# One row region per expert, three routing chunks and 135 items in a mixture-of-experts stage

**Profiler page.** One profiled execution on the slowest core, in us unless ns is written; L12 is line 12 of the kernel. 1 busy time (PEld: TensorE's weight loads), 2 busy tenths in 40 slices (PEclk: granted clock), 3 DMA queues, 4 the chain that ended last, 5 costly groups with the idle time before them and its releaser, 6 DMA issues.

```text
span 1476.0 us, 28238 instructions
## 1 busy us (share of the span) xinstructions
PE 1344.4 (91%) x7392; PEld 1094.5 (74%) x7393; DVE 779.9 (53%) x2093; ACT 527.4 (36%) x1125; POOL 637.7 (43%) x784
## 2 busy tenths in 40 slices
PE   7988991699677899999999999999899999999996
PEld 4544651588566788888888888888787777777775
DVE  3788657544232344444454444444566666666664
ACT  4655662223111232322322232323443443443441
POOL 3543771057877756303203205000564655555522
PEclk9999996799888999999999999999999999999998
DMA  8785662156666658534334324110343343343412
GB/s 271 231 269 189 208 190 94 36 159 225 203 211 208 206 178 248 167 121 142 96 96 135 99 96 124 57 50 26 76 120 81 104 117 82 98 118 81 103 40 57
DMA packets 157530, 199.80 MB, mean 135 GB/s; under 512 B 31664, under 2 KB 130480, under 8 KB 157488
## 3 DMA queue, kind: packets, MB, share of 16 engines
q0 software_dynamic: 42112, 101.74, 23.9%
q1 hardware_dynamic: 115376, 97.56, 21.5%
HBM read 130.56 MB, written 68.68 MB: 135 GB/s over the span
## 4 chain that ended last, share of the span: by engine, by line
PE 55%; POOL 4%; issue 3%; DVE 2%; ACT 2%; DMA 0%; DVEq 0%; ACTq 0%; POOLq 0%
PE bank L1084 30%; PE bank L1175 10%; PE bank L1161 5%; PE bank L1213 5%; PE bank L1108 3%; POOL work L718 2%; PE bank L1076 2%; ACT work L880 1%; ACT xg L905 1%; PE bank L1185 1%; DVE work L1645 1%; POOL rstd L560 1%; DMA w_hi<-in_w 0%; DVE work L1560 0%; PE bank L1199 0%
## 5 line engine op out<-in xcount | busy, mean ns | idle before, releaser
L849 ACT ACTIVATE hsT_hi<-bank 128x512 fp32r<-128x512 f32 x142 | 84.8, 598 | 427.4 <-PE bank L1108 427.4
L1585 DVE TENSOR_TENSOR work<-bank,work 128x512 f32<-128x512 f32 x142 | 98.2, 692 | 205.0 <-PE bank L1084 102.6
L1084 PE MATMUL bank<-w_hi,xsT_hi 128*128 x568 | 192.4, 420 | 0.0
L1175 PE MATMUL bank<-gw_sb,work 128*128 128x256 f32 x768 | 181.0, 386 | 0.9 <-ACT work L900 0.9
L1084 PE MATMUL bank<-w_lo,xsT_hi 128*128 x568 | 180.7, 400 | 0.0
L1084 PE MATMUL bank<-w_hi,xsT_lo 128*128 x568 | 177.7, 394 | 0.0
L1578 DVE TENSOR_TENSOR hsT_lo<-bank,hsT_hi 128x512 fp32r<-128x512 f32 x142 | 98.2, 692 | 132.3 <-ACT hsT_hi L849 132.3
L617 POOL DMA_DIRECT2D w_hi<-in_w x48 | 35.8, 763 | 304.7 <-PE bank L1084 304.4
L1175 PEld LDWEIGHTS bank<-gw_sb,work 128*128 128x128 f32 x768 | 141.4, 191 | 19.3 <-ACT work L900 1.1
L709 POOL DMA_INDIRECT work<-ys_dram,slot_now x128 | 125.0, 976 | 47.7 <-issue 34.1
L587 POOL DMA_INDIRECT xs_dram<-xg,slot_now x128 | 126.4, 987 | 38.6 <-issue 32.1
(11 more groups left out here) (165 smaller groups left out, 2336.6 us busy)
## 6 DMA issues: line engine op xcount, KB each, us to landing
work<-in_w POOLq DMA_DIRECT2D x48, 512.0 KB, 4.1
w_hi<-in_w POOLq DMA_DIRECT2D x48, 512.0 KB, 5.8
work<-xs_dram SPq DMA_DIRECT2D x142, 128.0 KB
ys_dram<-work SPq DMA_DIRECT2D x142, 128.0 KB
work<-in_x SPq DMA_DIRECT2D x16, 512.0 KB, 5.8
x_dram<-work SPq DMA_DIRECT2D x16, 512.0 KB, 3.1
n_dram<-work SPq DMA_DIRECT2D x16, 512.0 KB, 3.3
xg<-n_dram POOLq DMA_DIRECT2D x16, 512.0 KB, 4.9
```

What stands on the lines that cost most here:

```text
L1084: mm = pe.matmul(to, a[:, k * P:(k + 1) * P], w[:, ds(w_columns + k * n, n)], start=(a is hi and w is w_hi and k == 0), stop=(a is lo and ...
L1175: mm = pe.matmul(bank[2 + pair][:, j * D:(j + 1) * D], hT[:, 2 * pair + j, k], gw_sb[:, layer, k], start=(k == 0), stop=(k == KD - 1))
L1585: dve.tensor_tensor(h_sb[:, i.slot], bank[4 + i.slot][:, :], g_sb[:, i.slot], ALU.mult).then_inc(h_done, 1)
```

**Old kernel.**

| what | value |
|---|---|
| median of three runs | 1481.55 us (1480.24 to 1482.7) |
| the profiled execution: its time, its span | 1477.65 us, 1476.0 us |
| mean granted TensorE clock | 0.962 |
| TensorE matmuls, busy | 1344.4 us (91%) |
| VectorE busy | 779.9 us (53%) |
| GpSimd busy | 637.7 us (43%) |
| ScalarE busy | 527.4 us (36%) |
| DMA | 199.80 MB, mean 135 GB/s |

**Computes.**

```python
def _L0_ffn_ref(x, wg, bg, w1, w3, w2):        # E = 8 experts, H = 256, F = 512
    xt = x.reshape(-1, H)                      # 8192 tokens
    scores = softmax(xt @ wg + bg)
    routing_weights, selected_experts = _sparsemixer_eval(scores, E)   # two experts per token
    comb = sum_k routing_weights[:, k] * (selected_experts[:, k] == e)
    for e in range(E):
        h = gelu(xt @ w1[e]) * (xt @ w3[e])
        out = out + comb[:, e:e + 1] * (h @ w2[e])

x = x + _L0_gnn_ref(_layernorm(x), adj, nodemask, ...)     # attention
x = x + _L0_ffn_ref(_layernorm(x), ...)                    # feed-forward by experts
x = x + _L1_gnn_ref(_layernorm(x), adj, ...)               # graph convolution
x = x + _L1_ffn_ref(_layernorm(x), ...)
```

**Patch.**

- `xs_dram` becomes one buffer in which every expert has a fixed region of 65 tiles, so that a row's place needs only the running count of its expert, not the totals of all. `ys_dram` becomes one buffer too.
- Routing runs in three chunks of 6, 7 and 3 groups. Chunk 0 is routed in attention from group 7 on, chunk 1 in its groups 14 and 15 with the ranks right after, chunk 2 between the feed-forward's items 4 to 13.
- The first part has 41 items, all full tiles of chunk 0; its leftover rows go into the second part with those of chunks 1 and 2, and each expert is padded once. There are 135 items instead of 142.
- Tables tell which row an item starts at (`row_of`) and where a token's result lies in `ys_dram` (`y_slot`). SyncE reads the row into a register for each load, and stores the 8 padding tiles itself; the zero fill of the first part's buffer goes.
- GpSimd scatters 8, 6, 6, 6, 2 and 0 tiles before the weight loads of experts 2 to 7, where it scattered 0, 2, 2, 2, 2 and 2 groups of 4. Chunk 2's 12 tiles are scattered after those loads.
- The gathers of the first two groups of the third stage, and the sum, statistics and norm of its first group, come after the last item; before, the gathers came after the tenth weight load and the sum and statistics inside the feed-forward.

```diff
-FG = 5
+CHUNK_G = (6, 7, 3)
+CHUNK_T = tuple(GT * n for n in CHUNK_G)
+FG = CHUNK_G[0]
+REGION_T = TILES + 1
 MOST_PAD = E0 * (P - 1) // P
-PART_ITEMS = tuple(2 * t + MOST_PAD for t in PART_T)
-FI = PART_ITEMS[0]
-ITEMS = sum(PART_ITEMS)
+FI = 2 * CHUNK_T[0] - MOST_PAD
+ITEMS = 2 * TILES + MOST_PAD
+PART_ITEMS = (FI, ITEMS - FI)
+ROWS = (E0 * REGION_T + MOST_PAD) * P
...
-        GROUPS_BEFORE_LOAD = (0, 2, 2, 2, 2, 2)
-        ROUTE_AT = 6
-        X2_AT = FI + 41
+        TILES_BEFORE_LOAD = (8, 6, 6, 6, 2, 0)
+        ROUTE_AT = (7, 14)
...
-                if 3 <= g and ZERO_AT * (g - 3) < FI:
-                    zero_rows(0, ZERO_AT * (g - 3), min(ZERO_AT, FI - ZERO_AT * (g - 3)))
...
+            def rows_of(i):
+                return ds(sp.value_load(row_of[0:1, ds(i.n, 1)], min_val=0, max_val=ROWS - P), P)
...
+                sp.dma_start(xs[:, i.slot], xs_dram[rows_of(i), :]).then_inc(xs_in[i.slot], 16)
...
+            def pad():
+
+                for e in range(E0):
+                    row = sp.value_load(pad_i[0:1, e:e + 1], min_val=0, max_val=ROWS - P)
+                    sp.dma_start(xs_dram[ds(row, P), :], zero[:, :]).then_inc(padded, 16)
...
+            all_scattered(FG)
+            sp.wait_ge(tabled, 1)
...
+            looped(sp, 4, 24, stage_f)
+            sp.wait_ge(tabled, 2)
+            pad()
+            looped(sp, 24, FI - 1, stage_f)
+            straight(FI - 1, FI, stage_f)
+            all_scattered(GROUPS)
...
-                if g >= SCATTER_FROM and unit < GT * FG:
-                    scatter(unit // GT, unit % GT, 0)
+                for u in range(2 if g == SCATTER_FROM else 1 if g > SCATTER_FROM else 0):
+                    scatter(unit // GT, unit % GT)
                     unit += 1
-            assert unit == GT * FG
+            for unit in range(unit, GT * FG):
+                scatter(unit // GT, unit % GT)
             rsqrt_x1(GROUPS - 1)
...
+            unit = GT * FG
+            pool.wait_ge(routed, 2)
+            for q, tiles in zip(range(2, E0), TILES_BEFORE_LOAD):
+                for unit in range(unit, unit + tiles):
+                    scatter(unit // GT, unit % GT)
+                unit += 1 if tiles else 0
+                prepare(q, q, q % 2)
+            assert unit == CHUNK_T0[2]
+            pool.wait_ge(routed, 3)
+            for unit in range(unit, TILES):
+                scatter(unit // GT, unit % GT)
             for q in (E0, E0 + 1):
                 prepare(q, q - E0, q % 2)
...
-            for s in range(2):
-                pool.wait_ge(ys_out[s], 16 * ((FI + 1 - s) // 2))
-            for s in range(2):
-                pool.wait_ge(scattered[s], 2 * GT * 16 * GROUPS // 2)
-            for par in range(2):
-                gather_y(At(0, par), 0)
             with pool.Fori(E0 // 2 + 1, E0 - 1, 1) as h:
...
+            for s in range(2):
+                pool.wait_ge(scattered[s], 2 * GT * 16 * GROUPS // 2)
+                pool.wait_ge(ys_out[s], 16 * ((ITEMS + 1 - s) // 2))
+            pool.wait_ge(y_placed, 1)
+            for par in range(2):
+                gather_y(At(0, par))
             norm2(At(0, 0))
...
+            looped(pe, 12, FI - 1, stage_f(True, True, True))
+            pe.wait_ge(tabled, 2)
+            looped(pe, FI - 1, ITEMS - 1, stage_f(True, True, True))
...
+            def items(part):
+
+                n, at = PART_ITEMS[part], part * FI
+                past = tile_e[:, 0:n, :]
+                count = tile_f[:, 0:n]
+                step(dve.tensor_tensor(past, const_of("item", 1)[:, 0:n].unsqueeze(2).to_broadcast([1, n, E0]),
+                                       n_end[0:1, :].unsqueeze(1).to_broadcast([1, n, E0]), ALU.is_ge))
+                step(dve.tensor_reduce(count, past, AX.X, ALU.add))
...
+            def y_slots(first, last):
+
+                at = slot_f.rearrange("p t c -> p (t c)")
+                starts = y_from.rearrange("p e c -> p (e c)")
+                for k in range(first, last):
+                    step(dve.tensor_scalar(y_at[:, 1], at, starts[:, k:k + 1], y_add[:, k:k + 1], ALU.is_ge, ALU.mult))
+                    step(dve.tensor_tensor(y_at[:, 0], y_at[:, 0], y_at[:, 1], ALU.add))
...
+                for part in range(2):
+                    if g == ROUTE_AT[part]:
+                        route[part].logits()
+                        route[part].scores()
+                    elif g == ROUTE_AT[part] + 1:
+                        route[part].choice(1)
...
             sub_max(GROUPS - 1)
+            route[1].counts()
             prob(GROUPS - 1)
+            route[1].places()
             add_x1(GROUPS - 1)
             stats_x1(GROUPS - 1)
-            route1.logits()
-            route1.scores()
-            route1.softmax()
...
-            route1.tables()
+            route[1].slots()
             straight(0, 1, stage_f(True, False, False))
             straight(1, 2, stage_f(True, True, False))
             straight(2, 4, stage_f(True, True, True))
-            looped(dve, 4, X2_AT, stage_f(True, True, True))
-
-
+            route[2].logits()
+            straight(4, 5, stage_f(True, True, True))
+            route[2].scores()
...
+            straight(13, 14, stage_f(True, True, True))
+            second_counts()
+            straight(14, 15, stage_f(True, True, True))
+            items(1)
+            straight(15, 16, stage_f(True, True, True))
+            y_offsets()
+            for k in range(4):
+                straight(16 + k, 17 + k, stage_f(True, True, True))
+                y_slots(4 * k, 4 * k + 4)
+            looped(dve, 20, ITEMS - 1, stage_f(True, True, True))
+            straight(ITEMS - 1, ITEMS, stage_f(True, True, True))
+            straight(ITEMS, ITEMS + 1, stage_f(False, True, True))
+            straight(ITEMS + 1, ITEMS + 2, stage_f(False, False, True))
             add_x2(At(0, 0), 0)
             add_x2(At(0, 0), 1)
-            looped(dve, X2_AT, X2_AT + 2, stage_f(True, True, True))
             stats_x2(At(0, 0))
```

More of the change, by code:

```diff
@@ L40 @@
 E1 = 16
-FG = 5
+CHUNK_G = (6, 7, 3)
+CHUNK_T = tuple(GT * n for n in CHUNK_G)
+CHUNK_T0 = tuple(sum(CHUNK_T[0:i]) for i in range(3))
+HT = max(CHUNK_T)
+FG = CHUNK_G[0]
 XS = 7
-PART_T0 = (0, FG * GT)
-PART_T = (FG * GT, TILES - FG * GT)
-HT = max(PART_T)
+REGION_T = TILES + 1
 MOST_PAD = E0 * (P - 1) // P
-PART_ITEMS = tuple(2 * t + MOST_PAD for t in PART_T)
-FI = PART_ITEMS[0]
-ITEMS = sum(PART_ITEMS)
-ZERO_AT = 8
+FI = 2 * CHUNK_T[0] - MOST_PAD
+ITEMS = 2 * TILES + MOST_PAD
+PART_ITEMS = (FI, ITEMS - FI)
+ROWS = (E0 * REGION_T + MOST_PAD) * P
 WEIGHTS = 2 * KD * F0 + KF * D
 LOADS = 2 * E0
-SPARE = E0
 EPS = 1e-5
@@ L115, in program @@
         n1_dram = dram("n1_dram", TOKENS)
-        xs_dram = [dram(f"xs_dram{part}", (PART_ITEMS[part] + SPARE) * P) for part in range(2)]
-        ys_dram = [dram(f"ys_dram{part}", PART_ITEMS[part] * P) for part in range(2)]
+        xs_dram = dram("xs_dram", ROWS)
+        ys_dram = dram("ys_dram", ITEMS * P)
         work = sb("work", [P, 25600])
@@ L576, in load_for_scatter, with scatter @@
                 pool.dma_start(xg[:, q % 2], tokens4(n1_dram, q)).then_inc(xg_in[q % 2], 16)
-            def scatter(q, j, part):
+            def scatter(q, j):
                 if j == 0:
@@ L586, in scatter @@
                     at = slot_now[:, q % 2, 2 * j + c:2 * j + c + 1].bitcast(U32)
[L587 removed]
+                    pool.indirect_dma_start(xs_dram, IndirectOffsetOnAxis(ap=at, axis=0),
                                             xg[:, q % 2, j], None).then_inc(scattered[q % 2], 16)
@@ L639, in prepare @@
                     load_raw(e + 1 if isinstance(e, int) and e < E0 - 1 else 0 if isinstance(e, int) else e + 1)
[L641 to L646, removed]
             rsqrt_x(0)
@@ L672, in _, with gather_y @@
                     rsqrt_x1(g - 1)
-                if g >= SCATTER_FROM and unit < GT * FG:
-                    scatter(unit // GT, unit % GT, 0)
+                for u in range(2 if g == SCATTER_FROM else 1 if g > SCATTER_FROM else 0):
+                    scatter(unit // GT, unit % GT)
                     unit += 1
-            assert unit == GT * FG
+            for unit in range(unit, GT * FG):
+                scatter(unit // GT, unit % GT)
             rsqrt_x1(GROUPS - 1)
[L679 to L691, removed]
+            unit = GT * FG
[8 more added lines that the diff above has]
+            for unit in range(unit, TILES):
+                scatter(unit // GT, unit % GT)
             for q in (E0, E0 + 1):
                 prepare(q, q - E0, q % 2)
-            def gather_y(g, part):
+            def gather_y(g):
                 wait(pool, x2_done, g.n - 1)
@@ L749, in _ @@
             pool.memset(n3z.rearrange("p j k g n -> p (j k g n)"), 0.0).then_inc(n3z_zeroed, 1)
+            for s in range(2):
[4 more added lines that the diff above has]
+                gather_y(At(0, par))
             norm2(At(0, 0))
```

(168 more changed lines are left out.)

203 lines of the change are left out of this document (84 added, 119 removed).

**Outcome.** The edit cost 3.2% of the run time.

| | before | after |
|---|---|---|
| median | 1482.12 us (4 runs) | 1529.72 us (4 runs, 1524.13 to 1532.84) |
| ratio to before | | 1.0317, 95% interval 1.0285 to 1.035 |
| span of the profiled execution | 1476.0 us | 1527.4 us |
| first item's first matmuls start at | 273.0 us | 271.3 us |
| ScalarE busy | 527.4 us | 682.9 us |

The change made the kernel 3.2% slower. Seven items fewer are done, 206 matmul records less, and yet TensorE is busy for as long as before, while ScalarE is busy 155 us more.

A forecast was written before the change was run, and what follows sets the result against it. TensorE was taken to set the feed-forward's pace. Terms of -34 (items), -7 (earlier start), -25 (weights), +35 (third stage) and +6 (routing, tables, padding) made -25 us from 1481.55: 1456 us, range 1432 to 1481.

The forecast's parts named there:

- the old pace, 4.87 us an item: Feed-forward: TensorE sets the pace, 30 matmuls to an item, 4.87 us per item at the full granted clock.
- The way named to a slower kernel: Chunk 1 stretches attention by 30 us and uneven experts keep weight waits at 40 us: about 1492 us; slower 0.11.
- Seven items fewer, 34 us: Feed-forward: 135 items instead of 142 save 34 us.
- The first item 7 us earlier: Between attention and feed-forward: less routing in the 49 us idle stretch, but added costs; first item starts only some 7 us earlier.
- 15 us for attention: Attention's last two groups: chunk 1's routing enters there, charged 15 us.
- 10 us for scatters: After attention's loop: four tiles scattered there, eight DMAs of 0.99 us plus about 0.3 us issue idle each, 10 us.
- Weights, 25 us gained with 19 us of waiting left at the border: First part's 39.5 us of weight waits nearly end; 19 us wait left at second part; gain 25 us with the clock.
- Chunk 2, tables and padding between the items, 6 us: Between feed-forward items: chunk 2's routing, the item tables and the padding stores cost about 6 us.
- The third stage 35 us later: After the last item: its store, two gather groups, add, statistics and norm leave TensorE idle, 35 us with the clock.

**Why the prediction was wrong.**

The forecast was 25 us faster, 1456 us in a range of 1432 to 1481; the kernel became 47.6 us slower, 1529.72 us.

**The main cause is ScalarE's activation tables.** The changed routing puts the third chunk's last Exp directly ahead of ScalarE's feed-forward loop, which runs Copy and Gelu. Where the loop was entered behind a Gelu, no pass loads a table; entered behind an Exp, every pass of two items loads two tables, 1283 ns each, in the path from TensorE's transposes to VectorE's product. An item then takes 5.30 us on the mean instead of 4.88. With two items moved in front of the loop, so that a Gelu stands there, the changed kernel took 1483.67 us (46 us less) at 4.86 us an item; with a small Exp alone put ahead of the loop of the kernel before, that kernel took 1528.29 us instead of 1481.57, at 5.29 us an item. Removing and adding the cause moved the time by the same 46 to 47 us. Why the compiled loop has its loads inside in the one case and none in the other, the runs do not show.

The step that failed is a missing one. The sum took the old pace, 4.87 us an item, for granted, since TensorE limits the items, and priced only the routing, the tables and the padding stores between them; it has no term for ScalarE, which was busy for 36% of the span. But ScalarE's work stands in a chain, transposes to hsT_hi and matmuls to Gelu, and 2.57 us of loads in a pass of 9.74 us do not fit in the slack of that chain: 0.84 us of them are paid. The way named to a slower kernel was another one, an attention stretched by 30 us with 40 us of waits for weights left. Attention's last matmuls did come 23 us later in the changed kernel (253.0 against 229.9 us), but the idle stretch behind them was 25 us shorter, and no wait for weights was left; it made nothing of the loss.

With the tables out of the loop the rest can be judged term by term; the sum was still 27 us too hopeful, 1483.67 against 1456. The terms are read from one profiled execution of each kernel; with the tables out of the loop its span is 8.8 us above that of the kernel before, while the medians are 2.1 us apart, so several us of a term can be the spread between executions.

- *Seven items fewer, 34 us*: right. The pace is 4.86 us where the tables stay put, so seven items are 34 us; the stretch behind the first 40 items took 467.1 us in place of 497.8.
- *The first item 7 us earlier*: the right size, in part by luck. It started at 271.3 us in the changed kernel and at 264.2 us with the tables out of the loop, against 273.0 before, although 44 tiles were no longer routed there; attention's last matmuls came 23 us later in the one and 15 us in the other, and the idle stretch behind them was 24 to 25 us shorter. The forecast charged 15 us for attention and 10 us for scatters against an idle stretch of 49 us, and did not say why 7 us would be left. The start varies by itself, too: in the kernel before with the small Exp, which stands behind this point, it was 276.1 us.
- *Weights, 25 us gained with 19 us of waiting left at the border*: half right. All waits for weights in the first part are gone (39.5 us before), and a new wait of 17.5 us (22.1 us with the tables out of the loop) stands at the border between the two parts, behind the scatter of the last twelve tiles. TensorE waits there for the second part's first rows, and not, as forecast, for its first weights. That the smaller scatters alone ended the old waits is not shown, for TensorE stood still elsewhere in this part, which gave GpSimd time as well.
- *Chunk 2, tables and padding between the items, 6 us*: much too small; this is the term that ate the gain of the one before. With the tables out of the loop the first 40 items took 265.6 us (264.2 to 529.8), where before 40 items took 247.0, and the two terms together had promised 19 us less. In it are 20.1 us of waits for VectorE, five of them, the longest 8.0 us, and one of 7.6 us for the rows of item 24, whose load stands behind the eight padding stores in SyncE's order. The forecast gives no working for its 6 us. In quiet stretches a routing step took about 0.25 us, but beside GpSimd's split of the weights into their high and low parts (w_hi, w_lo) the same steps took 2 us. With the split replaced by a shorter fill that reads nothing, which leaves w_lo out, the waits for VectorE fell to 6.7 us, and the first 40 items took 246.1 us. The granted clock was 0.77 in the 15 us around the longest wait.
- *The third stage 35 us later*: the right mechanism, a little too large. The stretch without TensorE work is 28.3 us; with the gathers, sum, statistics and norm of the first group put back ahead of the last item (on rows of the normed tokens in place of the results, so that the output of 1024 tokens is not the reference's) and the tables out of the loop, the kernel took 1455.34 us, 28.3 us less than with the tables alone.

On the tables, the Trainium skill's page "ScalarE: Activation LUTs", section "What ACT_TABLE_LOAD costs", gives about 1283 ns for a load and 1380 ns for a drain with it. The trace agrees on the first, 1283 ns for each of the loads; a drain of that size does not show on either side of a load: the one at 648.63 us begins where the activation from 648.23 us ends, and the Copy at 647.74 us begins where the load from 646.45 us ends. The Trainium skill's page "ScalarE activation tables: per-element evaluation and per-set limits", section "Table sets in the compiler and the runtime", says that the compiler places the loads block by block. Loads that return with every pass of a loop body, x62 and x65 here, agree with that; that the function run ahead of the loop decides whether the body has any is shown by the runs alone.

**What to carry to other kernels.**

When an activation of another table set is moved next to a loop, look at which function ScalarE ran last before the loop: with Exp there a loop of Copy and Gelu loaded two tables of 1283 ns in every pass and cost 46 us, and two items moved out of the loop, behind the Exp, gave the 46 us back. A busy share of 36% does not make an engine free; what counts is the slack of the chain that its instructions stand in. And work filled into gaps between items should be priced beside what the neighbour engine does there: VectorE's 0.26 us steps took 2 us while GpSimd subtracted SBUF tiles.

**What the runs showed of the hardware.**

VectorE's steps with two SBUF operands stood still while GpSimd's subtraction of two SBUF tiles ran: 1.97, 2.02 and 2.28 us in place of 0.25 to 0.26, while a reduction of one tile between them kept its 0.25 us, and so did the steps with two operands beside a fill that only writes. The table steps of 94 items went from 0.92 to 2.32 and from 0.93 to 2.99 us in the same way. The Trainium skill's page "SBUF — State Buffer", section "Who interferes with whom", states just this: a VectorE instruction with two SBUF inputs contends with a GpSimd instruction that reads SBUF, and not with one that only writes it. The runs agree.

Steps of another kind stood still beside the fill as well: steps that compare one tile with a scalar of each partition took 1.04 and 1.07 us while a fill ran, in place of 0.34 to 0.39, and 1.31 and 2.25 us beside a split. With the fill (GpSimd's line and VectorE's lines beside it):

```profile
381.48 0.95 POOL L632 MEMSET w_lo<- 128x1024 f32 x1 [0.81 <-DMA w_hi<-in_w]
...
380.77 0.34 DVE L1516 TENSOR_SCALAR y_at<-slot_f,y_from,y_add 128x128 f32<-128x128 f32 x1
381.48 1.04 DVE L1516 TENSOR_SCALAR y_at<-slot_f,y_from,y_add 128x128 f32<-128x128 f32 x1
```
